# Low parts by GpSimd, largest values over the partitions by TensorE, and band loads on two queues

## What was changed

Last stage. All six blocks are split now. ScalarE copies the high parts of blocks 0 to 2, VectorE those of blocks 3 to 5, and GpSimd subtracts for all six low parts, one instruction for each block. The second product runs in float16 throughout and begins when all low parts of the half image are there. The largest value goes over the partitions by a TensorE transpose, a VectorE reduction of the row and a TensorE product with ones. VectorE's order within a step is new (`normal` and `high` first), and ScalarE's GELUs come one block earlier.

Convolution. The four DMAs of a group's bands are issued by two queues, two by each; the third and fourth buffers come into use at groups 5 and 26. Weight sums and statistics are cut in smaller pieces.

First stage. ScalarE normalizes pair k-1 instead of k-2 in round k, VectorE takes statistics of each block as it is evicted, and the stores of the bands are spread over the loads of x.

```diff
-THIRD, FOURTH = 3, 24
+THIRD, FOURTH = 5, 26
+BUFS = [(0, 1, 0, 1, 0, 2)[u] if u <= THIRD else (1, 0, 2)[u % 3] if u < FOURTH else (3, 2, 1, 0)[(u - FOURTH) % 4]
...
         @block.sync
             for k in range(2, PAIRS):
+                i = k - 2
+                if i < W // KP:
+                    sp.wait_ge(ker_step, 8 + KP * (i + 1))
...
             for u in range(NCG):
-                load_bands(u)
+                load_bands(sp, u, range(RB) if u < 2 else range(RB // 2))
...
         @block.gpsimd
+            half = MT // 2
+            def low(u, m0, done):
+                pool.wait_ge(done, u + 1)
+                for m in range(m0, m0 + half):
+                    last = pool.tensor_tensor(out=low_half(u, m, m + 1), in0=yslot(u)[:, 2 * m:2 * m + 2, :],
+                                              in1=hib(u, m, m + 1), op=ALU.subtract)
+                last.then_inc(lo2, 1)
             for s in range(FT + LAGF):
-                    pool.partition_all_reduce(gm[:, 1:2], gm[:, 0:1], P, RMAX).then_inc(gall, 1)
-                    pool.partition_all_reduce(gm[:, 7:8], gm[:, 6:7], P, RMAX).then_inc(gall2, 1)
+                if 0 <= s - LAGH < FT:
+                    low(s - LAGH, half, hiV)
+                if 0 <= s - LAGH < FT:
+                    low(s - LAGH, 0, hiA)
         @block.scalar
-            for k in range(PAIRS + 2):
+            for k in range(PAIRS + 1):
+                if k:
+                    deviation(k - 1)
                 if k < PAIRS:
                     bring(k)
-                if k >= 2:
-                    normal1(k - 2)
+                if k:
+                    normal1(k - 1)
...
+            for g in range(2, NCG):
+                load_bands(act, g, range(RB // 2, RB))
...
+            def high(u, m0, m1):
+                act.wait_ge(gelu, 3 * (u + 1))
+                if u >= 2:
                     act.wait_ge(mm2[1], u - 1)
+                last = act.activation(hib(u, m0, m1), yslot(u)[:, 2 * m0:2 * m1, :], ACT.Copy)
+                if m1 == MT // 2:
+                    last.then_inc(hiA, 1)
...
-                    if m in (0, 1, 3) and 0 <= k < FT:
-                        high(k, min(m, 2))
+                    if m < 2 and 0 <= k < FT:
+                        high(k, 2 * m, m + 2)
-                    if m >= 4 and 0 <= u < FT:
-                        gelus(u, m - 4)
+                    if m >= 3 and 0 <= u < FT and not first:
+                        gelus(u, m - 3)
...
         @block.vector
-            def low(u, part):
-                v.tensor_tensor(out=low_half(u, m0, m1), in0=yslot(u)[:, 2 * m0:2 * m1, :], in1=hib(u, m0, m1),
-                                op=ALU.subtract).then_inc(lo2, 1)
+            def high(u):
+                dve.wait_ge(gelu, 3 * (u + 1))
+                if u >= 2:
+                    dve.wait_ge(mm2[1], u - 1)
+                v.tensor_copy(hib(u, MT // 2, MT), yslot(u)[:, MT:2 * MT, :]).then_inc(hiV, 1)
+            def over_row(k, g):
+                dve.wait_ge(gtr[k], g)
+                v.tensor_reduce(gs[0:1, k:k + 1], row, AX.X, ALU.max).then_inc(gone[k], 1)
...
+                if s > 5 and s + 2 < FT:
+                    normal(s + 2)
+                if not first and 0 <= s - LAGH < FT:
+                    high(s - LAGH)
+                if first2:
+                    over_row(1, g2)
+                elif not first and 0 <= s - LAGF < FT:
                     final(s - LAGF)
+                if first:
+                    scale(g)
+                elif 1 <= s <= FT:
                     largest(s - 1)
...
         @block.tensor
+            def as_row(k, largest, g):
+                pe.wait_ge(largest, g)
+                t.transpose(row, gm[:, 6 * k:6 * k + 1], identf[:, :]).then_inc(gtr[k], 1)
+            def to_all(k, done, g):
+                pe.wait_ge(gone[k], g)
+                t.matmul(top[k], ones[0:1, :], gs[0:1, k:k + 1], start=True, stop=True).then_inc(done, 1)
             def products(u, m):
-                if m < MF:
-                    return ((W2F, yslot(u)[:, 2 * m:2 * m + 2, :]),)
-                return ((W2T[:, m, :], hib(u, m, m + 1)), (W2T[:, m, :], low_half(u, m, m + 1)))
+                return hib(u, m, m + 1), low_half(u, m, m + 1)
             def lower(u, m):
                 if m == 0:
-                    pe.wait_ge(gelu, 3 * u + 1)
+                    pe.wait_ge(lo2, 2 * u + 2)
...
-                if m == MF:
-                    pe.wait_ge(lo2, 2 * u + 1)
-                if m == MT // 2:
-                    pe.wait_ge(lo2, 2 * u + 2)
```

More of the change, by code:

```diff
@@ L46 @@
 OW = HALF + QTR
-WTN = (3 * HID + MT * C) // 2 + C
-PREP = 15
-ARENA = 52544
+WTN = (3 * HID + MT * C) // 2
+PREP = 14
+ARENA = 52480
 YR, Y2R = 9, 8
@@ L110, in build @@
         wb_at = [R, R + WW, XB, spare]
-        assert spare + WW <= XB + NN * CG * (FOURTH - 1)
+        assert WW <= NN * CG * ROOM[THIRD] and spare + WW <= XB + NN * CG * ROOM[FOURTH]
         WF = [view(at, WW) for at in wb_at]
@@ L183, in build @@
         xA, xB = bank[6], bank[7]
+        row = xB[0:1, QTR:QTR + P]
+        top = [xB[:, QTR + P + k:QTR + P + k + 1] for k in range(2)]
         consts = sem("consts"); zeroed = sem("zeroed"); ld_k = sem("ld_k"); ker_step = sem("ker_step")
@@ L201, in build @@
         gmx = sem("gmx"); gall = sem("gall"); gsc_t = sem("gsc_t"); gsc = sem("gsc")
-        gelu = sem("gelu"); hi2 = sem("hi2"); lo2 = sem("lo2")
+        gelu = sem("gelu"); hiA = sem("hiA"); hiV = sem("hiV"); lo2 = sem("lo2")
         mm2 = [sem("mm2a"), sem("mm2b")]; ev2 = sem("ev2"); amx2 = sem("amx2")
-        gmx2 = sem("gmx2"); gall2 = sem("gall2"); gsc2_t = sem("gsc2_t"); gsc2 = sem("gsc2")
+        gmx2 = sem("gmx2"); gtr = [sem(f"gtr{i}") for i in range(2)]; gone = [sem(f"gone{i}") for i in range(2)]; gall2 = sem("gall2"); gsc2_t = sem("gsc2_t"); gsc2 = sem("gsc2")
         xps = sem("xps"); fin = sem("fin"); f15 = sem("f15")
@@ L257, in taken, with load_bands @@
             return batch_of(i) + 1
+        def load_bands(q, u, rows):
+            q.wait_ge(blank, 1 if u < THIRD else 2 if u < FOURTH else 3)
+            if user_before(u) >= 0:
+                q.wait_ge(conv, user_before(u) + 1)
+            for r in rows:
+                dst = WF[BUFS[u]][r * W:(r + 1) * W].rearrange("p (c q) -> p c q", c=CG)
+                q.dma_start(dst[:, :, (r + 1) * W:(r + 1 + KS) * W], kz_d[u].rearrange("w (c q) -> w c q", c=CG)) \
+                    .then_inc(ld_wb[BUFS[u]], 16)
         @block.sync
@@ L273, in _ @@
             for k in range(2, PAIRS):
+                i = k - 2
+                if i < W // KP:
+                    sp.wait_ge(ker_step, 8 + KP * (i + 1))
+                    for h in range(2):
+                        sp.dma_start(kz_d[:, KP * i:KP * (i + 1), h * KW:(h + 1) * KW],
+                                     KX[h * NCG:(h + 1) * NCG, KP * i:KP * (i + 1)].rearrange("p w s a u -> p w (s a u)")) \
+                            .then_inc(st_ker[i], 16)
                 sp.wait_ge(tr1, NB * (k - 1))
                 load_x(k)
[L276 to L289, removed]
             for done in st_ker:
@@ L412, in normal1 @@
                 last.then_inc(xnA, 1)
-            for k in range(PAIRS + 2):
+            for k in range(PAIRS + 1):
+                if k:
+                    deviation(k - 1)
                 if k < PAIRS:
                     bring(k)
-                if 1 <= k <= PAIRS:
-                    deviation(k - 1)
-                if k >= 2:
-                    normal1(k - 2)
+                if k:
+                    normal1(k - 1)
             def sign(dst, src, mean):
                 act.activation(dst, src, ACT.Sign, bias=mean, scale=1.0).then_inc(prep_sign, 1)
-            for g in range(0, NCG, 2):
-                if g == 24:
-                    act.wait_ge(conv, g)
+            for done in st_ker:
+                act.wait_ge(done, 32)
+            for g in range(2, NCG):
+                load_bands(act, g, range(RB // 2, RB))
+                if g == 25:
+                    act.wait_ge(conv, 24)
                     for q in range(GROUPS):
@@ L505, in _ @@
                     deviation2(0)
-                u, k, w = s - LAGA, s - LAGH, s - LAGE
+                u, k, w, first = s - LAGA, s - LAGH, s - LAGE, s % GT == 0
                 if 0 <= w < FT:
@@ L522, in _ @@
                             deviation2(b)
-                if 0 <= u < FT:
-                    gelus(u, 2)
+                if 0 <= u < FT and first:
+                    for part in range(3):
+                        gelus(u, part)
         @block.vector
@@ L582, in stats1 @@
                     dve.wait_ge(xnV, k - 2)
-                for n in range(2 * NB):
-                    v.bn_stats(ST[:, n, :], X1[:, 2 * NB * k + n, :]).then_inc(bn, 1)
+                for j in range(NB):
+                    dve.wait_ge(ev_x, NB * k + j + 1)
+                    for n in (j, j + NB):
```

(70 more changed lines are left out.)

81 lines of the change are left out of this document (29 added, 52 removed).

## What the kernel has to compute

```python
x = x + dwconv7x7(_ln_c(x), w_sym)          # per-channel 7x7 convolution, w_sym = mean of 4 rotations
t = _to_tokens(x)                           # (16, 1024, 192)
h = _bitlinear(_ln_t(t), W1, b1)            # 192 -> 768
h = jax.nn.gelu(h, approximate=False)
t = t + _bitlinear(h, W2, b2)               # 768 -> 192
# _bitlinear(x, W, b): y = x @ sign(W - group mean).T + b, then for each of 5 groups of 3 images
#   gamma = max|y|; y = clip(y * 128 / (gamma + 1e-5), -128 + 1e-5, 128 - 1e-5)
# the 16th image is in no group: its bitlinear output is zero
```

## Baseline

| | before |
|---|---|
| median of 3 runs | 724.5 us |
| the profiled execution, its own time | 720.01 us |
| its span in the profile | 718.2 us |
| PE busy | 531.3 us (74%) |
| VectorE (DVE) busy | 509.3 us (71%) |
| ScalarE (ACT) busy | 410.9 us (57%) |
| GpSimd (POOL) busy | 16.4 us (2%) |
| mean granted clock | 0.883 |

### Profiler output for the unedited kernel

One profiled execution on the slowest core, in us unless ns is written; L12 is line 12 of the kernel. 1 busy time (PEld: TensorE's weight loads), 2 busy tenths in 40 slices (PEclk: granted clock), 3 DMA queues, 4 the chain that ended last, 5 costly groups with the idle time before them and its releaser, 6 DMA issues.

```text
span 718.2 us, 9636 instructions
## 1 busy us (share of the span) xinstructions
PE 531.3 (74%) x3522; PEld 365.9 (51%) x3522; DVE 509.3 (71%) x1119; ACT 410.9 (57%) x642; POOL 16.4 (2%) x25
## 2 busy tenths in 40 slices
PE   3326266996786983556787887989898989889863
PEld 3225166996686983223333443545454545445542
DVE  7967921221117788699888677799999999988752
ACT  2649920000000401344899788899999999999910
POOL 4000100000000000000000000000000000000000
PEclk9756678999798995788999898999999999999985
DMA  7997204655445437900011000111221233123454
GB/s 194 317 307 189 56 26 136 171 158 138 136 138 142 126 82 297 372 12 0 2 42 45 23 22 23 39 50 52 81 89 45 81 118 110 59 72 116 134 171 154
DMA packets 55268, 81.27 MB, mean 113 GB/s; under 512 B 7161, under 2 KB 38905, under 8 KB 55222
## 3 DMA queue, kind: packets, MB, share of 16 engines
q1 hardware_dynamic: 53664, 79.49, 36.8%
q10 hardware_dynamic: 1558, 1.18, 0.6%
HBM read 53.12 MB, written 27.53 MB: 112 GB/s over the span
## 4 chain that ended last, share of the span: by engine, by line
PE 32%; ACT 27%; DVE 17%; issue 10%; DMA 8%; SPq 5%; POOL 0%; DVEq 0%; POOLq 0%; ACTq 0%
PE bank L845 14%; ACT arena L477 9%; ACT arena L471 7%; PE bank L915 6%; DMA arena<-kz_d 5%; ACT arena L485 4%; DVE ST L584 2%; PE bank L894 2%; ACT arena L494 2%; DVE arena L665 2%; ACT arena L457 2%; PE bank L896 2%; PE bank L895 2%; ACT arena L459 2%; SPq L288 2%
## 5 line engine op out<-in xcount | busy, mean ns | idle before, releaser
L845 PE MATMUL bank<-arena 128*128 128x112 f32 (+1 forms) x1152 | 144.0, 291 | 40.1 <-DMA arena<-kz_d 22.4
L845 PEld LDWEIGHTS bank<-arena 128*128 128x128 f32 x1152 | 141.5, 206 | 42.4 <-ACT arena L410 17.8
L471 ACT ACTIVATE arena<-bank,b1s 128x512 f32<-128x512 f32 x180 | 125.4, 699 | 59.9 <-PE bank L896 59.3
L915 PE MATMUL bank<-arena 128*128 128x512 f32 (+1 forms) x360 | 123.8, 441 | 35.4 <-ACT arena L494 35.4
L732 DVE TENSOR_TENSOR arena<-arena 128x1024 f16<-128x1024 f32 (+1 forms) x60 | 98.7, 1659 | 26.7 <-ACT arena L485 26.6
L649 DVE TENSOR_TENSOR arena<-bank,arena 128x512 f32<-128x512 f32 x48 | 32.9, 689 | 112.8 <-PE bank L845 112.7
L737 DVE TENSOR_REDUCE am<-arena 128x1 f32<-128x3072 f32 x30 | 100.2, 3340 | 0.6 <-ACT arena L471 0.6
L477 ACT ACTIVATE arena<-arena,gm 128x1024 f32<-128x1024 f32 x90 | 100.4, 1165 | 0.0
L894 PE MATMUL bank<-arena 128*128 128x512 f16 x180 | 71.9, 400 | 33.5 <-DVE arena L727 12.7
L423 ACT ACTIVATE arena<-arena,wmean 51x576 f16<-51x576 f32 (+1 forms) x10 | 7.6, 840 | 149.6 <-DVE wmean L614 149.6
L485 ACT ACTIVATE arena<-arena 128x1024 f16<-128x1024 f32 (+1 forms) x90 | 82.6, 927 | 0.7 <-PE bank L925 0.7
(11 more groups left out here) (113 smaller groups left out, 607.9 us busy)
## 6 DMA issues: line engine op xcount, KB each, us to landing
arena<-kz_d SPq DMA_DIRECT2D x192, 112.0 KB, 2.7
arena<-park_d SPq DMA_DIRECT2D x44, 384.0 KB, 3.5
park_d<-arena SPq DMA_DIRECT2D x6, 1536.0 KB, 13.9
arena<-x SPq DMA_DIRECT2D x8, 1024.0 KB, 10.1
out<-arena SPq DMA_DIRECT2D x32, 256.0 KB, 2.0
kz_d<-arena SPq DMA_DIRECT2D x8, 672.0 KB, 10.8
arena<-x SPq DMA_DIRECT2D x16, 256.0 KB, 11.0
out<-arena SPq DMA_DIRECT2D x64, 64.0 KB, 2.1
```

Of the source, the lines that this page charges most:

```text
L471: act.activation(yslot(s)[:, 2 * m:2 * m + 2, :], m1p[c % 2][:, :].rearrange("p (h n) -> p h n", h=2), ACT.Identity, bias=b1s[:, m:m + 1], ...
L845: last = t.matmul(ps[:, :, lo:hi], WB[BUFS[g]][:, 1 - db, c, :], xn[:, :, lo + db:hi + db], start=(db == 0), stop=(db == -1))
L915: last = t.matmul(o, wt[:, 0:P], src, start=(m == n == 0), stop=(m == MT - 1 and n == 1))
```

## Timing with the edit

The kernel now needs 3.4% less time.

| | before | after |
|---|---|---|
| median of 4 runs | 723.49 us (720.88 to 725.44) | 698.04 us (696.91 to 702.62) |
| ratio to before | | 0.9662, 95% interval 0.9607 to 0.9718 |
| the profiled execution, its own time | 720.01 us | 697.41 us |
| its span | 718.2 us | 695.6 us |
| PE, VectorE, ScalarE, GpSimd busy | 531.3, 509.3, 410.9, 16.4 us | 510.0, 455.9, 383.2, 217.0 us |

The account below looks back on a forecast made before the run. In the last stage no engine had much to spare: PE 90.6, VectorE 93.6, ScalarE 93.3 of 100 us busy. Sum: 724.5 - 20 + 3 - 7 - 3 = 697.5 us; 698 us predicted, range 676 to 732 us.

Parts of the forecast that it names:

- Full steps, 20 us: Last stage: a step falls from about 11.8 to about 11.0 us, 0.8 less over some 26 full steps, 20 us.
- GpSimd at about 2.5 ns a column: Last stage: GpSimd takes 3072 columns a step, 7.7 us at this price; floor 0.9 ns a column, 2.8 us.
- the strongest other way: Last stage: GpSimd over 3.5 ns a column or memory hold-up; step 12.6 us, about 738 us; slower by over 1%: 0.16.
- Bands, 7 us: Convolution: one queue's issuing is the limit, PE waited 20.5 us for bands; two queues give back about 7 us.
- First stage, 3 us: First stage: its shorter tail gives perhaps 3 us.
- Largest values over TensorE, 3 us back: Last stage: the way over PE costs a few hundred ns more at each of ten places, about 3 us back.

## Afterwards

### Why the prediction was right, and where its steps missed

698 us was predicted and 698.04 us measured, and that close a hit is luck: several terms missed by 10 us and more, and the errors cancelled. **The main cause is the one named: GpSimd took the subtractions from VectorE.** With them put back on VectorE and all else left, the kernel took 719.97 us for 698.04, VectorE was 98.0% busy, and the stretch in which the first product runs took 340.7 us for 317.0; it was 339.7 before the change. Without the offload the changed last stage, from the first product's first matmul to the end, was 10.0 us longer than the old one, and with it 10.9 us shorter. This does not show what the offload alone would bring in the old kernel, where VectorE had less to copy and to subtract; that was not tried.

- *Full steps, 20 us: the size of a step was right, their number was not.* The prediction said that a step falls from 11.8 to about 11.0 us, over 26 full steps. Only the steps 15 to 29 of 30 are full, and from 15 to 28 a step fell from 11.9 to 11.2 us in the mean, 9.7 us in all. VectorE, ScalarE and TensorE were busy about 9, 10 and 10 us a step, where at most 9.7 and 10.0 to 10.2 were forecast; VectorE's copy took 0.96 us, not 1.9. The other 13.7 us arose in the steps 9 to 14, which fell from 80.9 to 67.2 us, and the prediction did not look at them: it read one stretch of 100 us and took all steps to be like it. The relief of VectorE is not their cause, as they took 66.3 us with the subtractions put back on VectorE. In the old kernel TensorE waited 2.05 us for ScalarE in each of the steps 10 to 14, and its clock, 0.53 of full in the next 2.8 us, ran the float32 block in 1.98 us instead of 1.10. Taking that block alone out of the old kernel shortened these six steps by 5.0 us and the whole stretch by 7.6, but VectorE rose to 98.4% busy and the drain grew by 5.8: 720.97 us, no clear gain. What shortened the steps 9 to 14 beyond that, among the new orders of ScalarE and VectorE, stays open.
- *GpSimd at about 2.5 ns a column.* The price assumed, of which no row of the old kernel gave more than the floor of 0.9, was near: 1.17 us for 512 columns, 2.28 ns each, 7 us a half image. The Trainium skill, "GPSIMD Engine Reference", 3.1, has 4497 ns for a two-input operation of 2048 float32 columns, 2.2 ns a column; the rows agree within 4%.
- *Mutual hold-up of VectorE and GpSimd, the strongest other way.* It exists and is small. Four normalizations of VectorE took 2.42 us while GpSimd worked and 1.25 us when it did not; over all 120 they cost 8 us more than before (45.3 for 36.9), on an engine that was 82% busy. The Trainium skill, "SBUF — State Buffer", Who interferes with whom, says that such single-input instructions of VectorE, in a mode that uses both its ports, and GpSimd exclude each other for a whole instruction; the near doubling agrees. In the full steps the low parts did not set the pace: what the second product waited for there, 5.4 us in 100, was ScalarE's evictions.
- *The drain was left out, and this is the step that failed in the last stage.* "Over some 26 full steps" stops where the first product ends. The steps after it, in which GELU, splitting, second product and output of the last half images are left, stood in no term, and they grew from 84.1 to 95.9 us, 11.8 us. Up to the second product's end VectorE was busy for 46.0 of 55.0 us in the old kernel and for 29.7 of 66.0 in the new: the offload relieved it, but took more than it freed. GpSimd's six subtractions (7.5 us a half image) lie in a ring with VectorE's copy and the second product, which waits for all low parts at once. The slower engine is not the whole of it. With all subtractions back on VectorE the drain was still 93.1 us, with VectorE busy for 58.1 of 61.0, and splitting block 0 like the others, in the old kernel and without GpSimd, made it 5.8 us longer. So the added splitting lengthens the drain whoever subtracts; what the wait for all low parts at once adds was not tried apart. With the two engines sharing the last group's subtractions the drain was 85.6 us and the kernel took 686.25 us.
- *Bands, 7 us: the size was right and the reason wrong.* The convolution fell by 6.2 us. The prediction held that one queue's issuing was the limit and that a second queue would give 7 us back; this step failed. With all band loads put back on one queue the convolution fell by another 9.6 us, to 157.3, and the kernel took 685.59 us. What helped were the other edits of that stage. The traces point to the new use of the buffers (10.6 us between the evictions of groups 2 and 3 became 2.9) and the weight sums cut in pieces (a gap of 10.8 us between groups 33 and 34, with two reductions of 3.1 and 4.1 us in it, was gone, and with it a wait of TensorE of 5.7 us for these sums); these two were not tried apart. The second queue hurt because ScalarE's program issues ten weight loads, and later waits for the weight means, ahead of bands that TensorE needs. With ScalarE's share ended before those weight loads the convolution took 152.3 us and the kernel 681.35, so the second queue as such was worth 5 us, in the first half of the convolution.
- *First stage, 3 us.* The convolution began 5.3 us earlier, and 4.7 to 7.1 us earlier in the five other kernels with the same first stage. No experiment takes this stage's edits apart.
- *Largest values over TensorE, 3 us back.* The way from a group's maximum to the scale went from 1.5 to 5.0 us, and by the starts of TensorE's matmuls the steps 18 and 24, each at a group's end, took 13.5 us, where the step ahead of each took 10.5; before the change all four took 11.9. That is more than the few hundred ns forecast for each, yet with the scale made ahead of the normalizations, 1.1 us sooner, the kernel stayed at 698.12 us. How much this part costs in all stays open.

The sum of what was seen: 5.3 + 6.2 + 0.2 + 22.7 - 11.8 = 22.6 us, the difference of the two spans.

### What to carry to other kernels

Work that is moved to a slower, idle engine pays while the relieved engine is the limit; look at the fill and the drain of the pipeline by themselves, where the same move can set the pace and where sharing the work between both engines was best here. Count the full steps from the program before multiplying a gain by them: here they were 15 of 30, not 26. A second queue for loads is only as prompt as the program of the engine that owns it: list what stands ahead of each load in that program, with its waits. And read each phase of a skewed loop: steps with less work were here the slowest, and in them TensorE waited longest and ran at the lower clock behind each wait. A total that comes out right says little about its terms.

### What the runs showed of the hardware

- TensorE's clock fell within single steps of a busy stretch: 0.53 granted over the 2.8 us behind a wait of 2.05 us, 1.00 in steps whose wait was 1.18 us; the same pair of float32 matmul records took 1.98 and 1.10 us.
- GpSimd's subtraction of float32 and float16 columns to strided float16 took 1147 ns at best, 1165 in the median and 1922 ns at worst for 512 columns. In the run in which VectorE subtracted beside it, three pieces took 5.1 us instead of 3.4. The whole of that fell on one piece, the one that starts while VectorE subtracts: 3.98 us for it and the next, where two take 2.3. Four of VectorE's copies of 1536 columns took 1.5 to 1.8 us there instead of 0.96 (start, us, instruction; GpSimd's rows, then VectorE's):

```profile
637.75 1.17 POOL L373 TENSOR_TENSOR arena<-arena 128x512 f16<-128x512 f32 x1 [0.89 <-DVE arena L741]
638.87 3.98 POOL L373 TENSOR_TENSOR arena<-arena 128x512 f16<-128x512 f32 x2
...
638.64 2.11 DVE L745 TENSOR_TENSOR arena<-arena 128x1536 f16<-128x1536 f32 x1
...
642.17 1.49 DVE L741 CAST arena<-arena 128x1536 f16<-128x1536 f32 x1 [0.60 <-PE bank L967]
```

- Issuing ten weight loads of 114 to 115 KB on ScalarE's queue took from 160.3 to 173.1 us, one of them 5.4 us by itself, where a band load of 112 KB lands in about 3 us.
